# Cross-attention phases that project their first group early, and a delta rule that takes two time steps at once

### What does this kernel compute?

```python
qh, kh, vh = _split_heads(q @ Wq + bq), _split_heads(k @ Wk + bk), _split_heads(v @ Wv + bv)
att = softmax(einsum('bhqd,bhkd->bhqk', qh, kh) * scale)
out = einsum('bhqk,bhkd->bhqd', att, vh)          # merged heads, then @ Wo + bo
```

```python
def _step(Sst, inputs):
    q_t, k_t, v_t, a_t, b_t = inputs
    Sk = einsum('bhde,bhe->bhd', Sst, k_t)
    delta_gated = v_t - a_t[:, :, None] * Sk
    update = b * einsum('bhd,bhe->bhde', delta_gated, k_t)
    Sst = a * Sst + update
    o_t = einsum('bhde,bhe->bhd', Sst, q_t)
    return (Sst, o_t)
# then, per sequence and head over time and channel: mean, variance, normalise; scale, gate, @ Wo
```

### Which lines change?

In the three cross-attentions PE issues the first group's key projection (twice, into two banks), the query projection and the values before it waits for the previous phase's update of `x`. The first group's four masked key copies are no longer made by GpSimd: ACT makes two straight from PSUM (with a masked bias column), DVE the other two. `values_back` goes ahead of the next unit's transposes, and the next layer norm is applied one unit later. In the scan, the scratch loads go by group into `W`, each after its group's store in L3a. The recurrence takes two steps at once: keys, values and queries of odd steps are combined with those of even ones beforehand, a pair then has four DVE operations of two halves each, and ACT writes the decayed state into the third slot of the last sum; keys and queries come in time order from ACT. All 64 pairs are unrolled and all states are kept. The sums of outputs and of their squares are taken by ACT batch by batch.

```diff
 # PE, cross_attention
                 project_keys(0, PS[4])
+                pe.matmul(PS[3], w(f"{p}.k"), CTX[:], start=True, stop=True).then_inc(k_copy_psum, 1)
                 project_queries(0, PS[5])
-                project_values(0, PS[6])
+                project_values(0, PS[7])
+                freed = v_ready, v_ready.at(p, 0)
+                pe.wait_ge(x_updated.sem, x_updated.before[p])
                 for m in range(3):
                     scores(m)
...
+                    if e % 2 == 0 and m:
+                        freed = values_back(m // 2 - 1)
                     if m + 1 < GROUPS * HALVES:
                         transposes(m + 1)
-                    if e % 2 == 0 and m:
-                        freed = values_back(m // 2 - 1)
 # ACT, cross_attention
-                keys(0, PS[4])
+                act.wait_ge(k_psum.sem, k_psum.at(p, 0))
+                for r in range(2):
+                    ins = act.activation(KM[:, 0, :, r, :], tile(PS[4]), func, scale=col("lane", r), bias=col(f"{p}.bklane", r))
+                ins.then_inc(k_ready.sem, 1)
 # DVE, cross_attention
+                dve.wait_ge(k_copy_psum, CROSS3.index(p) + 1)
+                for r in range(2, 4):
+                    if p == "L0x":
+                        ins = dve.tensor_scalar(KM[:, 0, :, r, :], tile(PS[3]), 0.0, col("lane", r), ALU.max, ALU.mult)
+                    else:
+                        ins = dve.tensor_scalar(KM[:, 0, :, r, :], tile(PS[3]), col(f"{p}.bk"), col("lane", r), ALU.add, ALU.mult)
+                ins.then_inc(km_ready.sem, 1)
 # ACT, scan, for each pair j
+                    if j:
+                        act.wait_ge(scan_step.sem, scan_step.at("scan", 0, 8 * (j - 1) + 7))
+                    for h in range(2):
+                        ins = act.activation(SP3[:, j % 2, h, :, :, 2], HIST[:, j, HD * h:HD * h + HD, :], ACT.Copy, scale=A2[:, h, j:j + 1])
+                    if j + 1 < PAIRS:
+                        ins = first_column(j + 1)
+                    ins.then_inc(pair_ready, 1)
...
 # DVE, scan: before the recurrence
+                dve.tensor_tensor(SAB, SA, SBT, ALU.mult)
+                dve.tensor_tensor(heads(SV), heads(SV), wide(SBT), ALU.mult)
...
+                dve.tensor_tensor(T2, even(SK), even(SQ), ALU.mult)
+                dve.drain()
+                for h in range(2):
+                    dve.scalar_tensor_tensor(SKK[:, rows_of(h), :], SK[:, rows_of(h), :], -1.0, mid(SAB[:, h, :], 8), ALU.mult, ALU.mult)
+                dve.tensor_reduce(QD, turned(T2), AX_X, ALU.add)
+                dve.tensor_tensor(even(SQ), even(SQ), wide(one_of(SA, 0)), ALU.mult)
+                dve.drain()
+                dve.tensor_tensor(T1, odd(SKK), even(SK), ALU.mult)
+                dve.tensor_tensor(A2, one_of(SA, 0), one_of(SA, 1), ALU.mult)
+                dve.drain()
+                dve.tensor_reduce(EK, turned(T1), AX_X, ALU.add)
+                dve.tensor_tensor(even(SK), even(SK), wide(one_of(SA, 1)), ALU.mult)
+                dve.drain()
+                dve.tensor_tensor(T1, odd(SKK), wide(one_of(SA, 0)), ALU.mult)
+                dve.tensor_tensor(T2, even(SKK), wide(EK), ALU.mult)
+                dve.drain()
+                dve.tensor_tensor(odd(SKK), T1, T2, ALU.add)
+                dve.drain()
+                dve.tensor_tensor(T1, even(SV), wide(EK), ALU.mult)
+                dve.drain()
+                dve.tensor_tensor(odd(SV), odd(SV), T1, ALU.add).then_inc(scan_inputs, 1)
 # DVE, scan: outputs of a batch of 8 pairs: four products of 512, one of 128, one sum over 9 of 2304
 # DVE, scan: each pair j (waits on scan_step, as before, left out)
+                    for h in range(2):
+                        dve.tensor_tensor(SP9[:, j % 2, h, :, :, 0:HD], mid(HIST[:, j, rows_of(h), :], 2),
+                                          KKC[:, j // BATCH % 2, 2 * (j % BATCH):2 * (j % BATCH) + 2, rows_of(h)].unsqueeze(2).to_broadcast([P, 2, HD, HD]), ALU.mult
+                                          ).then_inc(scan_step.sem, 1)
+                    for h in range(2):
+                        dve.tensor_reduce(SU[:, j, h], SP9[:, j % 2, h], AX_X, ALU.add).then_inc(scan_step.sem, 1)
+                    for h in range(2):
+                        dve.tensor_tensor(SP3[:, j % 2, h, :, :, 0:2], SU[:, j, h].rearrange("p t f -> p f t").unsqueeze(2).to_broadcast([P, HD, HD, 2]),
+                                          mid(both_steps(SK, j, h), HD), ALU.mult).then_inc(scan_step.sem, 1)
+                    dve.wait_ge(pair_ready, j + 2)
+                    for h in range(2):
+                        dve.tensor_reduce(HIST[:, j + 1, rows_of(h), :], SP3[:, j % 2, h], AX_X, ALU.add).then_inc(scan_step.sem, 1)
+                    if j % BATCH == BATCH - 1:
+                        outputs(j // BATCH)
```

More of the change, by code:

```diff
@@ L56 @@
 LN_PHASES = tuple(p for p in PHASES if p not in ("scan", "L3o"))
-CHUNK = 16
+PAIRS = P // 2
+BATCH = 8
 def sections(parts):
@@ L88 @@
     [(f"{p}.{n}", HG) for p in SMALL for n in ("bq", "bk")]
-    + [(f"{p}.{n}", 1) for p in CROSS3 for n in ("bq", "bk")] + [("lane", 4)]
+    + [(f"{p}.{n}", 1) for p in CROSS3 for n in ("bq", "bk")] + [(f"{p}.bklane", 4) for p in CROSS3] + [("lane", 4)]
     + [("L1a.bq", 8), ("L1a.bk", 8), ("L1a.bv", 8)]
@@ L120, in passes @@
 def passes(phase):
-    return P // (2 * CHUNK) if phase == "scan" else GROUPS
+    return 1 if phase == "scan" else GROUPS
 def decoder(nc, x, ctx_t, mask1, mask3, w_all, cols, rows, consts, out, phases=PHASES):
@@ L231, in decoder @@
[L231 to L240, removed]
@@ L241, in decoder @@
-        CA = W[:, 6144:6208].rearrange("p (c t h) -> p c t h", c=2, t=CHUNK)
+        SQ = W[:, 0:2048].rearrange("p (f t) -> p f t", f=16)
+        SK = W[:, 2048:4096].rearrange("p (f t) -> p f t", f=16)
+        SV = W[:, 4096:6144].rearrange("p (f t) -> p f t", f=16)
+        SA = W[:, 6144:6400].rearrange("p (h t) -> p h t", h=2)
+        SBT = W[:, 6400:6656].rearrange("p (h t) -> p h t", h=2)
+        SKK = W[:, 6656:8704].rearrange("p (f t) -> p f t", f=16)
+        SAB = W[:, 8704:8960].rearrange("p (h t) -> p h t", h=2)
@@ new lines, in decoder @@
+        QPROD = W[:, 8960:11264].rearrange("p (f j t e) -> p f j t e", f=16, j=BATCH, t=2)
+        T1 = W[:, 11264:12288].rearrange("p (h e j) -> p h e j", h=2, e=HD)
+        T2 = W[:, 12288:13312].rearrange("p (h e j) -> p h e j", h=2, e=HD)
+        EK = W[:, 13312:13440].rearrange("p (h j) -> p h j", h=2)
+        QD = W[:, 13440:13568].rearrange("p (h j) -> p h j", h=2)
+        A2 = W[:, 13568:13696].rearrange("p (h j) -> p h j", h=2)
+        KKC = BIG[:, 0:512].rearrange("p (n t f) -> p n t f", n=2, t=2 * BATCH)
@@ new lines, in decoder @@
+        QC = BIG[:, 512:1024].rearrange("p (n j t f) -> p n j t f", n=2, j=BATCH, t=2)
+        SU = BIG[:, 2048:4096].rearrange("p (j h t f) -> p j h t f", j=PAIRS, h=2, t=2)
+        SP9 = BIG[:, 4096:4672].rearrange("p (n h t f e) -> p n h t f e", n=2, h=2, t=2, f=HD)
+        SP3 = BIG[:, 4672:5440].rearrange("p (n h f e t) -> p n h f e t", n=2, h=2, f=HD, e=HD)
+        JUNK = BIG[:, 5440:5568].rearrange("p (f t) -> p f t", f=HD)
+        SUMS = BIG[:, 5568:5600].rearrange("p (m h n) -> p m h n", m=2, h=2)
@@ L243, in decoder @@
+        SO = BIG[:, 5888:7936].rearrange("p (f t) -> p f t", f=16)
+        HIST = BIG[:, 8064:16384].rearrange("p (j f e) -> p j f e", j=PAIRS + 1, f=16)
         VE16 = tile(BIG[:, 8192:8704])
@@ L317, in decoder @@
         km_ready = signal("km_ready", cross(1))
+        k_copy_psum = sem("k_copy_psum")
         q_ready = signal("q_ready", {**each(SMALL, HG), "L1a": 8, **cross(1)})
@@ L390, in decoder @@
         scan_loaded = sem("scan_loaded")
-        scan_step = signal("scan_step", {"scan": 16 * CHUNK})
-        q_products = signal("q_products", {"scan": 2})
+        scan_step = signal("scan_step", {"scan": 8 * PAIRS})
+        q_products = sem("q_products")
+        o_ready = sem("o_ready")
         scan_inputs = sem("scan_inputs")
-        chunk_ready = signal("chunk_ready", {"scan": 2})
+        pair_ready = sem("pair_ready")
+        o_summed = sem("o_summed")
         scan_done = sem("scan_done")
@@ L457, in _, with load_group @@
                 if p == "L3a":
-                    with sp.Fori(0, GROUPS) as it:
+                    def load_group(it):
+                        sp.wait_ge(stored.sem, stored.before["L3a"] + 80 * (it + 1))
+                        part = slice(8 * GB * it, 8 * GB * (it + 1))
+                        for dst, n in ((SQ, "q"), (SK, "k"), (SV, "v"), (SA, "a"), (SBT, "b")):
+                            sp.dma_start(dst[part].rearrange("p f t -> p (f t)"),
+                                         scratch[n][it * GB:(it + 1) * GB].rearrange("b (g f) t -> (b g) (f t)", g=8)
+                                         ).then_inc(scan_loaded, 16)
+                    for it in range(GROUPS):
```

(123 more changed lines are left out.)

15 lines of the change are left out of this document (2 added, 13 removed).

### Where does the old version spend its time?

How to read it: one execution, slowest core, us unless ns; L and a number is a source line. 1 busy time by engine, 2 the same in 40 slices (tenths; PEclk the granted TensorE clock), 3 DMA queues, 4 the chain that set the end, 5 groups by cost and what they waited for, 6 DMA issues and landing times.

```text
span 2109.7 us, 28654 instructions
## 1 busy us (share of the span) xinstructions
PE 1431.8 (68%) x9652; PEld 1063.0 (50%) x9664; DVE 1307.3 (62%) x3591; ACT 797.3 (38%) x1246; POOL 159.1 (8%) x127
## 2 busy tenths in 40 slices
PE   5978979787339999969933598699888910000465
PEld 3967869454226888835522487455564410000344
DVE  4445444487875666647878644478575449997445
ACT  4354453365225545416634312166433310000122
POOL 2000000220000000012111000121000000000001
PEclk9999999799669999969966668799899965555668
DMA  3000000300000000000000000000000120001000
GB/s 95 2 0 0 0 0 1 127 11 1 0 0 1 1 1 1 6 6 11 6 1 0 0 0 0 5 6 6 1 0 0 49 81 1 1 1 45 10 5 20
DMA packets 19292, 26.67 MB, mean 13 GB/s; under 512 B 3184, under 2 KB 14448, under 8 KB 18288
## 3 DMA queue, kind: packets, MB, share of 16 engines
q1 hardware_dynamic: 19184, 25.32, 3.5%
HBM read 19.81 MB, written 5.51 MB: 12 GB/s over the span
## 4 chain that ended last, share of the span: by engine, by line
PE 49%; issue 22%; DVE 18%; ACT 6%; POOL 2%; DVEq 2%; DMA 1%; SPq 0%; POOLq 0%; ACTq 0%
PE PSA L750 3%; PE PSA L760 3%; PE PSA L577 3%; PE PSA L579 3%; PE PSA L910 2%; PE PSA L601 2%; PE PSA L1065 2%; PE PSA L1146 2%; DVE W L2228 2%; DVE W L2217 2%; PE PSA L1082 2%; PE PSA L686 2%; DVE BIG L2221 2%; DVE BIG L2224 2%; PE PSA L927 2%
## 5 line engine op out<-in xcount | busy, mean ns | idle before, releaser
L1173 PE MATMUL PSA<-W,TMP 128*128 128x128 f32 x32 | 8.3, 441 | 262.8 <-DVE TMP L2253 262.8
L495 POOL TENSOR_TENSOR RSTD<-VEPS,HALF 128x4 f32<-128x4 f32 x50 | 50.6, 1012 | 1312.2 <-DVE VEPS L1620 1312.2
L750 PE MATMUL PSA<-BIG 32*128 32x512 f32 x384 | 117.2, 711 | 41.6 <-POOL BIG L501 19.5
L1330 ACT ACTIVATE QK<-PSA 128x512 f32<-128x512 f32 x192 | 104.9, 595 | 98.1 <-PE PSA L760 98.1
L1173 PEld LDWEIGHTS PSA<-W,TMP 128*128 128x128 f32 x32 | 7.1, 328 | 264.0 <-DVE TMP L2253 264.0
L1734 DVE TENSOR_REDUCE MX<-PSA 128x8 f32<-128x1024 f32 x96 | 116.7, 1216 | 34.8 <-PE PSA L750 34.2
L760 PEld LDWEIGHTS PSA<-K,BIG 128*128 128x128 f32 x768 | 89.9, 148 | 79.3 <-ACT BIG L1323 63.6
L1323 ACT ACTIVATE BIG<-BIG 128x1024 f32<-128x1024 f32 x96 | 101.7, 1060 | 60.5 <-DVE BIG L1738 60.4
L1738 DVE TENSOR_TENSOR BIG<-PSA,MX 128x1024 f32<-128x1024 f32 x96 | 117.5, 1224 | 7.6 <-PE PSA L760 4.5
L760 PE MATMUL PSA<-K,BIG 128*128 128x128 f32 x768 | 110.4, 290 | 13.8 <-ACT BIG L1323 13.0
L1263 ACT ACTIVATE XNT<-PSA 128x512 f32<-128x512 f32 x44 | 26.2, 595 | 225.6 <-PE PSA L566 219.9
(11 more groups left out here) (350 smaller groups left out, 3606.6 us busy)
## 6 DMA issues: line engine op xcount, KB each, us to landing
CTX<-in_ctx_t SPq DMA_DIRECT2D x16, 256.0 KB, 3.0
W<-in_w SPq DMA_DIRECT2D x1, 2048.0 KB, 7.4
W<-in_w SPq DMA_DIRECT2D x2, 768.0 KB, 5.5
W<-in_w SPq DMA_DIRECT2D x1, 1412.0 KB, 12.3
ROWS<-in_rows SPq DMA_DIRECT2D x1, 1232.0 KB, 11.4
W<-in_w SPq DMA_DIRECT2D x2, 512.0 KB, 11.0
scratch_q<-BIG SPq DMA_DIRECT2D x4, 256.0 KB, 2.4
scratch_k<-BIG SPq DMA_DIRECT2D x4, 256.0 KB, 2.8
```

Source lines behind the costliest of these rows:

```text
L750: mm = pe.matmul(banks[n], QN[r, it % 2, tok(i)], KM[r, it % 2, i].rearrange("p r t -> p (r t)"), start=p != "L1x", stop=True, skip_group_ ...
L1330: act.activation(PT[:, m % 2, c, :], PS[4 + c], ACT.Copy).then_inc(p_ready.sem, 1)
```

### What were the times without the change?

| | |
|---|---|
| time, median of three | 2110.52 us |
| profiled execution: its time, its span | 2111.45 us, 2109.7 us |
| PE busy / DVE busy / ACT busy / POOL busy | 1431.8 / 1307.3 / 797.3 / 159.1 us |
| mean granted TensorE clock | 0.815 of full speed |
| GpSimd's key masks (L501), all 48 | 74.2 us |
| scan: last scratch load lands, by the chain of waits | 1714.8 us |
| scan: first step begins | 1722.3 us |
| scan: last chunk's sum ends, group statistics begin | 1928.7 us |
| scan: the last of three passes over `SO` for the statistics ends | 1935.6 us |
| idle of DVE before its score maxima (L1734), nearly all until PE's scores (L750) | 34.8 us |

### What happened to the run time?

The edit saved 4.5% of the run time.

The changed kernel takes 2016.19 us (median of four, 2015.38 to 2016.68) against 2110.59 us beside it: a ratio of 0.9552, interval 0.9536 to 0.9569, 94.4 us less. The forecast was 2038 us with a range of 2018 to 2060: the right direction, but 22 us too few, and 2 us outside the range. The spans of the two profiled executions are 2109.7 and 2014.0 us; the table splits their difference at the same instructions in both traces (starts of DVE's score maxima, of L2a's first gate addition and of its last masking by `tri`, of L3a's last normalisation and of the scan's first scaled statistic). Differences are taken before rounding.

A forecast was written before the change was run, and what follows sets the result against it. The prediction took DVE as the scan's path and GpSimd's masks as the wait at cross-attention starts. Scan -47 and starts about -25 made -72, giving 2038 us, range 2018 to 2060.

The forecast's parts named there:

- The scan's sum: Scan with its preparation, loads and statistics: DVE is the path, and pairs of steps change the time by -47 us.
- Recurrence and outputs: Scan, first step to statistics: 64 pairs take 113 us and eight output batches 42, 155 against 206: -51 us.
- Preparation: Work ahead of the scan's recurrence: grows from 7.5 us to about 21, some 18 operations: +13.5 us.
- Loads: Scan: earlier loads give back about 4 us.
- Statistics: Scan: having ACT take the statistics gives back about 5 us.
- ACT in the chain: Scan pairs: ACT's three small activations end in about 0.9 us, DVE needs 1.2 us first, so no wait.
- The rival: Scan: ACT's link makes each pair a serial chain of about 3.4 us, adding 105, near 2143 us; slower 0.02.
- the starts of the cross-attentions: Three phase starts: PE's 29.3 us waiting for GpSimd's masks shrinks to some 2 us a phase: about -25 us.
- The order of the transposes: Within the cross-attention phases: DVE is nearly full, so the new place of the values' transposes counts nothing.
- the cross-attention term: The cross-attentions' whole share of the forecast: about -25 us, all from the three phase starts.

### Why was the prediction right about the scan and short on the cross-attentions?

**The main cause.** Of the 94.4 us, about half is the delta rule by pairs: with the cross-attention edits alone the kernel takes 2065.85 us, and the changed one 2016.19. In the trace the scan gives 46.9 us. The other half is 48 us ahead of the scan, of which 33.8 are three phase starts of 11.2 to 11.3 us each; with the first key masks put back on GpSimd alone the kernel took 2043.87 us, so that edit carries 27.7, 26.2 of it in the starts.

**The scan's sum held, term by term.** It was reckoned that a DVE operation of 64 elements holds the engine for about 134 ns, half of it fixed, so that a pair with twice the elements in four operations would take 1.77 us against 2.40 for two steps. The trace has 1.75. Recurrence and outputs: -51 forecast, -50.9 measured (206.4 to 155.5). Preparation: +13.5 and +12.9 (counted to the first step and the first pair themselves, -51.5 and +13.5). Loads: -4 and -4.1. Statistics: -5 and -4.8. The fixed share by this trace (128 elements by 0.20 us, less 0.133 for the elements) is 67 ns. The Trainium skill, "Vector Engine (DVE) Microarchitecture Reference", section 5.2, gives 1.0417 ns a column and about 75 ns an instruction, taken there from 1024 columns up. The trace agrees in the slope (134 ns at 64 elements and 200 at 128 make 1.03 ns an element) and lies a little under in the fixed part.

**ACT in the chain: no wait, as forecast.** The rival was a serial chain of 3.4 us a pair. ACT's three activations end 0.38 us before DVE's sum begins, and 55 of 56 gaps between pairs inside a batch are 1.74 to 1.76 us.

**The step that failed: the starts of the cross-attentions, -25 forecast, -33.8 measured.** The prediction took the 29.3 us in which PE's rows name GpSimd as the releaser, and left 2 us a phase (which makes 23.3; it wrote about 25). That row holds only the last of several waits in a row. From the update of `x` to the first maximum L0x took 16.9 us: projections and keys 2.9, then 5.5 in which the keys lay ready while GpSimd waited for DVE's statistics (the layer norm's root stands ahead of the masks in its queue), then 6.2 of masks, then the scores. After, it is 5.75. Masks on ACT and DVE are free of the mask time and of the wait on the root, 8.5 to 8.9 us a phase by the run that put them back on GpSimd. The rest, 2.3 to 2.8 us a phase, is mainly the early projections, 1.7 to 2.7 by the run that put only those behind the update again. These shares hold some clock: with 3.47 us of idle fill ahead of L2a the third start took 10.5 us at a granted clock of 1.00, and 13.4 at 0.75 in the changed kernel, with the same code. The gain as a whole is not the clock's: from the update to the first maximum L1x took 17.8 us before and 5.5 after, at 0.60 and 0.58. The sum should have been made of the interval between two instructions on the path, not of one releaser's share.

**The term that was missing: the clock in code that nobody changed.** L2a lost 7.4 us with the same instructions in the same order. Its time follows TensorE's granted clock: a stretch of some 110 matmuls took 22.7 us at 0.50, which is 1.2 GHz, and 12.2 at 1.00, which is 2.4 GHz, with DVE and ACT as busy as ever. Over the runs of this study L2a took 128.2 us at a mean granted clock of 0.92, 142.6 at 0.80 and 154.2 at 0.73, with the other runs in the same order between. This is why the two small edits of the change can't be priced by their totals: with the projections back behind the update the kernel was 8 us faster (2008.01), although each start grew by 1.7 to 2.7 us, because L2a then took 128.2 us; with the old order in the units it was 17 us slower, 11.5 of them in L2a. An idle fill of 3.47 us ahead of L2a cost nothing (2015.96; its delay came back in L2x, at a higher clock), one of 6.35 cost 16.8, with one execution of four 13.5 to 15.3 us below the others. So a gain of the order of 10 us in this kernel is partly luck of place, and so, for the most part, are the 10.0 us that the change gained in stretches that it hardly touches: without them the time would have been near 2026 us, inside the range. What decides where the clock falls was not found.

**The order of the transposes: nothing forecast, and about nothing at the same clock.** The prediction counted nothing for it, because DVE is nearly full in the phases. With the old order put back the units took 5.6 us more in sum, 9.4 of them in L0x, less 1.2 and 2.5 in the other two. Where the granted clock is 1.00 in both kernels the new order gains 3.3 us in L0x and loses 1.0 in L1x and 2.9 in L2x. The rest of L0x's 9.4 lies in its last three units, 14.4 us at 0.65 with the old order and 8.4 at 1.00 with the new one. Whether the order holds the clock up there is not shown. The 4.0 us between L2x's last unit and the end of L3a that remain when the order's 2.6 are taken off go with the clock too, 0.91 before, 0.94 with the old order put back and 0.95 after; they were not separated further.

**The range.** Beside the starts' 8.8 us, 4.3 in the units and 10.0 in the stretches between them make up the 23.1 that the cross-attention term missed; the largest part of the 10.0, L2a's 7.4, is in code without edits. A range for a kernel whose clock falls and rises this often needs that spread: L2a alone has 26 us.

### What carries over to other kernels?

Price a serial start from the first instruction that frees it to the first that uses it, and ask of each engine in between what else stands ahead in its queue: in this kernel a root of 1.01 us that waited for statistics held four masks behind it for 5.5 us. An operation split into few elements is priced by its fixed share: here, about twice the elements in half as many DVE operations of 64 took a quarter off, not a half. Where TensorE works in bursts, compare stretches of unchanged code with the granted clock beside them before a few us are put down to an edit.

### What did the runs show that was not expected?

- A delay can be free: 3.47 us of idle fill ahead of a phase left the kernel at 2015.96 us against 2016.19. It delayed the phase by 4.9 us, and the next phase's start (3.0) and units (1.9) gave that back at a higher granted clock.
- The same program can fall to either side: 2019.33 us and three times 2032.8 to 2034.6, with the whole span's mean granted clock at 0.838 and at 0.831 to 0.832. The kernel before did it too: measured beside the four runs that took one part of the change alone or put one back, it took 2107.0 to 2110.0 us five times at 0.817 to 0.818, and 2118.5 and 2119.5 at 0.813.
- GpSimd took 1565 ns for a mask of 512 elements with a scalar column, from SBUF. DVE took 546 ns for an operation with scalar columns of the same size from SBUF (L2317), and 744 for a mask from PSUM with L0x's ReLU in the same operation; ACT took 772 for a mask from PSUM with the bias. The Trainium skill, "GPSIMD Engine Reference", section 4.1, calls one-input elementwise operations roughly line-rate on GpSimd. Here, with a scalar column as the second operand, the rate is about a third of DVE's, and the measurement decides.
